# GpSimd rounds h to bf16 and a DMA transpose turns it per chunk; first norm folded into a centred Wq; x2 in a ring of six; task lists reordered

## What was changed

- ScalarE still rounds h; GpSimd takes the constant off and writes bf16 `hq`; one DMA transpose per chunk (128 x 1024, bf16) fills `hqT`. The eight TensorE transposes of `hq_T` and ScalarE's copy of 128 x 1024 are gone, with the half bank that they used. A new h enters `bank67` after `s_hr` of the chunk before and `s_out` of the one before that; the output of chunk c is written after h of chunk c+1 has been rounded.
- First norm: TensorE transposes x itself; Wq is centred once (its column means taken off), and ScalarE multiplies q by 1/std while it copies q out of PSUM, in two pieces of 128 columns. GpSimd's `norm1` is gone.
- Variance and root of the first norm of chunk r and of the second norm of chunk r-4 are one instruction each (four columns instead of two).
- x2 lies in a ring of six buffers; the DMA copy `keep` is gone.
- The lists of all five engines are reordered, with other lags; the last lag is 8 instead of 9.

```diff
             def turn_hq(c):                                   # SP, in place of keep
+                sp.wait_ge(s_hq, c.number + 1)
+                if c.has(2):
+                    sp.wait_ge(s_out_ps, c.number - 1)
+                sp.dma_start(hqT[:, c.slot].rearrange("p t j n -> p (t j) n"), hq[:, c.slot].rearrange("p t f -> p (t f)"),
+                             transpose=True).then_inc(hq_turned[c.slot], 16)
...
-                for task, lag in ((store, 9), (load_res, 3), (load_x, 0), (load_ctx, 0), (keep, 6)):
+                for task, lag in ((load_x, 0), (load_res, 4), (turn_hq, 7), (load_ctx, 0), (store, 8)):
...
+            def variances(r):                                 # POOL
+                cols = r.columns()
+                if r.first:
+                    pool.wait_ge(s_mv1, r.number + 1)
+                if r.late:
+                    pool.wait_ge(s_mv2, r.number - BEHIND + 1)
+                pool.tensor_scalar(var[:, r.slot, cols], mv[:, r.slot, cols, 1], LN_EPS, None, ALU.add).then_inc(s_var, 1)
+                if r.late:
+                    pool.tensor_scalar(neg_m2[:, r.slot], mv[:, r.slot, NT:2 * NT, 0], -1.0, None, ALU.mult).then_inc(s_neg_m2, 1)
+            def roots(r):
...
+                pool.tensor_tensor(rstd[:, r.slot, cols], var[:, r.slot, cols], neg_half[:, cols], ALU.pow).then_inc(s_rstd, 1)
+            def quant_h(c):
+                pool.wait_ge(s_hr, c.number + 1)
+                if c.has(2):
+                    pool.wait_ge(hq_turned[c.slot], 16 * c.turn)
+                pool.tensor_scalar(hq[:, c.slot], hr[:, c.slot], -ROUND, 1.0, ALU.add, ALU.mult).then_inc(s_hq, 1)
...
-                for task, lag in ((hit_pairs, 3), (roll_sum, 3), (near_heads, 3), (variance2, 4), (root2, 4),
-                                  (norm2, 4), (spread, 3), (round_x, 4), (variance1, 0), (quant_x, 4), (root1, 0),
-                                  (norm1, 0), (prob, 2), (hit, 2)):
+                for task, lag in ((hit_pairs, 3), (round_x, 5), (roll_sum, 3), (quant_x, 5), (near_heads, 3),
+                                  (quant_h, 7), (spread, 3), (variances, 0), (roots, 0), (norm2, 4), (prob, 2),
+                                  (hit, 2)):
...
+                dve.wait_ge(s_wq_mean, 1)                     # DVE, once
+                vec.scalar_tensor_tensor(wq_mid[:, :], bank3[:, 0:128], -1.0 / D, wq_s[:, :], ALU.mult, ALU.add).then_inc(s_wq_mid, 1)
...
-                for task, lag in ((grow, 3), (same, 3), (total, 3), (inv_total, 3), (peak2, 6), (residual, 4),
-                                  (unit2, 6), (stats2, 4), (stats1, 0), (scale2, 6), (moments2, 4), (spectrum, 2),
-                                  (conv_left_4, 5), (turn_near, 3), (conv_right_4, 5), (conv_left_5, 5), (peak1, 4),
-                                  (conv_right_5, 5), (moments1, 0), (unit1, 4), (scale1, 4), (largest, 2),
-                                  (finish, 6), (drop, 2), (lags, 2), (below, 2), (inv_below, 2), (shift, 2)):
+                for task, lag in ((drop, 3), (moments1, 1), (lags, 3), (below, 3), (peak2, 7), (inv_below, 3),
+                                  (shift, 3), (grow, 3), (unit2, 7), (same, 3), (total, 3), (scale2, 7),
+                                  (inv_total, 3), (conv_left_4, 6), (peak1, 5), (conv_left_5, 6), (unit1, 5),
+                                  (scale1, 5), (conv_right_5, 6), (conv_right_4, 6), (spectrum, 2), (stats1, 0),
+                                  (finish, 8), (residual, 4), (turn_near, 3), (stats2, 4), (largest, 2), (moments2, 4)):
...
             def q_k(c):                                       # ACT
                 act.wait_ge(s_qk_ps, c.number + 1)
-                sc.copy(qk[:, c.slot].rearrange("p n t d -> p (n t d)"), bank01[:, 1]).then_inc(s_qk, 1)
+                sc.copy(qk[:, c.slot, 1].rearrange("p t d -> p (t d)"), bank01[:, 1, TOK:2 * TOK])
+                act.wait_ge(s_rstd, c.number + 1)
+                for t in range(NT):
+                    last = sc.activation(qk[:, c.slot, 0, t], bank01[:, 1, t * D:(t + 1) * D], ACT.Copy, scale=rstd[:, c.slot, t:t + 1])
+                last.then_inc(s_qk, 1)
...
-                for task, lag in ((xc, 0), (hq_T, 5), (silu_product, 4), (silu, 4), (tanh_drop, 1), (mixed, 2),
-                                  (q_k, 0), (xq_T, 3), (q_spectrum, 0), (middle_tap_4, 3), (round_h, 4), (v, 0),
-                                  (middle_tap_5, 3)):
+                for task, lag in ((silu_product, 5), (v, 1), (silu, 5), (xc, 0), (xq_T, 4), (tanh_drop, 1), (q_k, 0),
+                                  (middle_tap_4, 4), (middle_tap_5, 4), (round_h, 5), (q_spectrum, 0), (mixed, 2)):
...
             def h_T(c):                                       # PE
...
                 if c.has(1):
-                    pe.wait_ge(s_hqT, c.number)
-                    pe.wait_ge(s_out, c.number)
+                    pe.wait_ge(s_hr, c.number)
+                if c.has(OUT_BEHIND + 1):
+                    pe.wait_ge(s_out, c.number - OUT_BEHIND)
...
             def output(c):
-                pe.wait_ge(s_hqT, c.number + 1)
+                pe.wait_ge(hq_turned[c.slot], 16 * c.turn + 16)
+                pe.wait_ge(s_hr, min(c.number + OUT_BEHIND + 1, CHUNKS))
+                if c.has(1):
+                    pe.wait_ge(s_out, c.number)
...
-                for task, lag in ((hq_T, 6), (corr, 2), (q_and_k, 1), (output, 6), (mixed, 3), (h_T, 5), (xq_T, 4),
-                                  (project, 3), (dft, 1), (hidden_4, 4), (hidden_5, 4), (values, 1), (hidden_conv, 4),
-                                  (xc_T, 0)):
+                for task, lag in ((xc_T, 0), (corr, 1), (xq_T, 4), (h_T, 5), (q_and_k, 0), (hidden_4, 4),
+                                  (hidden_5, 4), (hidden_conv, 4), (dft, 0), (mixed, 2), (values, 0), (output, 6),
+                                  (project, 2)):
```

More of the change, by code:

```diff
@@ L46 @@
 ROUND = 1.5 * 2.0 ** 23
-HALF = 1536.0
-HALF_BITS = 0x6600
 JP = 1
@@ L51 @@
 PAD = L + 2
+OUT_BEHIND = 1
+X2_RING = 6
+BEHIND = 4
 NEAR = 32 // DH
@@ L57 @@
 T_COLS = T_ROLL + DH
-LAST_LAG = 9
+LAST_LAG = 8
 def tables():
@@ L104, in has, with __init__, columns @@
         return self.number >= n
+class Round:
+    def __init__(self, number):
+        self.number, self.slot = number, number % 2
+        self.first, self.late = number < CHUNKS, number >= BEHIND
+    def columns(self):
+        return slice(0 if self.first else NT, 2 * NT if self.late else NT)
 class Step:
@@ L115, in __call__, with round @@
         return Chunk(c, c % 2, c // 2) if 0 <= c < CHUNKS else None
+    def round(self, lag):
+        r = self.step - lag
+        return Round(r) if 0 <= r < CHUNKS + BEHIND else None
 def steps(engine, step):
@@ L159, in build @@
         round_s = sb("round_s", [128, 1])
-        neg_half = sb("neg_half", [128, NT])
+        neg_half = sb("neg_half", [128, 2 * NT])
+        wq_mid = sb("wq_mid", [128, 128])
         x_in, ctx_in = sb("x_in", [128, 2, NT, D]), sb("ctx_in", [128, 2, NT, D])
@@ L165, in build @@
         st1, st2 = sb("st1", [128, 2, NT, 6]), sb("st2", [128, 2, NT, 6])
[L166 to L170, removed]
+        mv = sb("mv", [128, 2, 2 * NT, 2])
+        var = sb("var", [128, 2, 2 * NT])
+        neg_m2 = sb("neg_m2", [128, 2, NT])
+        rstd = sb("rstd", [128, 2, 2 * NT])
+        xn2 = sb("xn2", [128, 2, NT, D])
         xcT = sb("xcT", [128, 2, 2, TOK])
@@ L189, in build @@
         mixedT = sb("mixedT", [128, 2, TOK])
-        x2 = sb("x2", [128, 2, NT, D])
+        x2 = sb("x2", [128, X2_RING, NT, D])
         am1, unit1_s, scale1_s = (sb(n, [128, 2, NT]) for n in ("am1", "unit1_s", "scale1_s"))
@@ L197, in build @@
         hr = sb("hr", [128, 2, NT, F])
-        hr16 = hr[:, :, :, :].bitcast(fp16).rearrange("p s t (f w) -> p s t f w", w=2)[:, :, :, :, 0]
-        hqT = sb("hqT", [128, 2, JT, TOK], bf16)
-        x2_late = sb("x2_late", [128, 2, NT, D])
+        hq = sb("hq", [128, 2, NT, F], bf16)
+        hqT = sb("hqT", [128, 2, NT, JT, 128], bf16)
         res = sb("res", [128, 2, NT, D])
@@ L208, in build @@
         bank2, bank3 = bank
-        hqT_ps = bank67[:, 0, :].bitcast(fp16).rearrange("p (j t) -> p j t", j=JT)
         s_table, s_wqkvo, s_w12, s_conv = sem("s_table"), sem("s_wqkvo"), sem("s_w12"), sem("s_conv")
-        x_loaded, ctx_loaded, res_loaded, x2_kept, out_stored = (
-            [sem(f"{n}{i}") for i in range(2)] for n in ("x_loaded", "ctx_loaded", "res_loaded", "x2_kept", "out_stored"))
+        x_loaded, ctx_loaded, res_loaded, hq_turned, out_stored = (
+            [sem(f"{n}{i}") for i in range(2)] for n in ("x_loaded", "ctx_loaded", "res_loaded", "hq_turned", "out_stored"))
         s_const, s_wabs, s_wmean, s_wbase, s_wscale = (
@@ L219, in build @@
             sem(n) for n in ("s_wr", "s_wc", "s_wq", "s_wtap", "s_w1T_ps", "s_w2T_ps", "s_wtapT_ps", "s_weights"))
[L221 removed]
```

(93 more changed lines are left out.)

20 lines of the change are left out of this document (2 added, 18 removed).

## What the kernel has to compute

```python
# x, ctx: 64 x 64 x 128; 16 heads of 8; top 4
Q = layernorm(x) @ wq;  K = ctx @ wk;  V = ctx @ wv          # layernorm: (x - m) / sqrt(v + 1e-5)
corr = irfft(rfft(Q) * conj(rfft(K)))                        # along the 64 positions
top_vals, top_idx = top_k(corr, 4); w = softmax(top_vals)
out = sum_i w_i * roll(V, top_idx_i within the 8 of a head)
x = x + out @ wo
# feed-forward: weights rounded to -1, 0, 1; activations rounded to 8 bits per token
h = bit_linear(layernorm(x), w1)                             # 128 -> 512
h = silu(depthwise_conv1d(h))                                # 3 taps along the positions
return x + bit_linear(h, w2)                                 # act_quant(h) = round(h * 127/max|h|) * max|h|/127
```

## Baseline

| what | value |
|---|---|
| time, median of 3 | 208.5 us |
| the profiled execution | 206.27 us, span 204.5 us |
| PE busy | 175.3 us (86%) |
| DVE busy | 166.9 us (82%) |
| POOL busy | 132.2 us (65%) |
| ACT busy | 126.6 us (62%) |
| share of the last chain: PE, ACT, DVE, POOL | 71%, 8%, 7%, 6% |
| granted TensorE clock, mean | 0.964 of full speed |

### Its profile

The page is one execution under the profiler, slowest core; times in us unless marked ns, Lnnn a source line. Parts: engine busy times, 40 slices in busy tenths (PEclk is TensorE's granted clock), DMA queues, the critical chain, the costliest instruction groups (busy, mean ns, idle before and its releaser), DMA issues.

```text
span 204.5 us, 4916 instructions
## 1 busy us (share of the span) xinstructions
PE 175.3 (86%) x1420; PEld 148.5 (73%) x1420; DVE 166.9 (82%) x770; ACT 126.6 (62%) x242; POOL 132.2 (65%) x328
## 2 busy tenths in 40 slices
PE   0488877979999999999999999999999996949632
PEld 0357655868989898989898989898989784837421
DVE  1478768789999999999999999999999899673631
ACT  0323342577777777777777777777777758572821
POOL 3125788887788888888887888878884848360000
PEclk9999999999999999999999999999999999985975
DMA  5802210111112121212121212122020210101000
GB/s 147 227 8 77 56 51 26 53 55 53 53 51 80 53 80 51 80 55 77 51 80 55 80 51 79 55 79 79 5 77 3 77 55 0 55 0 51 0 26 26
DMA packets 22187, 11.83 MB, mean 58 GB/s; under 512 B 2449, under 2 KB 22033, under 8 KB 22161
## 3 DMA queue, kind: packets, MB, share of 16 engines
q1 hardware_dynamic: 22160, 11.52, 19.4%
HBM read 7.32 MB, written 2.10 MB: 46 GB/s over the span
## 4 chain that ended last, share of the span: by engine, by line
PE 71%; ACT 8%; DVE 7%; POOL 6%; issue 5%; DMA 1%; DVEq 0%; ACTq 0%; POOLq 0%
PE bank L874 11%; PE bank L900 8%; PE bank L827 8%; PE bank L889 7%; PE bank L809 6%; PE bank L850 6%; PE bank L835 5%; PE bank L908 4%; PE bank L916 4%; ACT hr L746 3%; PE bank L797 3%; PE bank L857 3%; PE bank L819 3%; ACT hqT L752 2%; PE bank L866 2%
## 5 line engine op out<-in xcount | busy, mean ns | idle before, releaser
L711 ACT ACTIVATE y<-bank,conv_bias,taps 128x256 f32<-128x256 f32 x48 | 25.8, 571 | 11.6 <-PE bank L874 10.7
L874 PE MATMUL bank<-xqT,w1T 128*128 128x256 f32 x96 | 26.4, 412 | 0.5 <-ACT xqT L701 0.5
L605 DVE SCALAR_TENSOR_TENSOR y<-bank,taps,y 128x252 f32<-128x252 f32 x48 | 21.4, 473 | 6.4 <-ACT y L711 6.4
L746 ACT ACTIVATE hr<-bank,round_s,scale_s 128x512 f32<-128x512 f32 x32 | 23.1, 779 | 3.1 <-DVE scale_s L641 3.1
L318 POOL TENSOR_TENSOR rstd<-var,neg_half 128x2 f32<-128x2 f32 x32 | 22.7, 710 | 1.7
L889 PE MATMUL bank<-xqT,w1T_tap 128*128 128x256 f32 x96 | 23.6, 382 | 0.0
L632 DVE TENSOR_REDUCE am<-bank 128x2 f32<-128x1024 f32 x16 | 19.4, 1210 | 4.8 <-PE bank L900 4.8
L874 PEld LDWEIGHTS bank<-xqT,w1T 128*128 128x128 f32 x96 | 17.6, 197 | 7.6 <-issue 4.3
L693 ACT COPY q_spec<-bank 128x512 f32<-128x512 f32 x16 | 9.4, 586 | 19.7 <-PE bank L827 19.7
L313 POOL TENSOR_SCALAR var<-mv 128x2 f32<-128x2 f32 x32 | 7.6, 236 | 21.4 <-DVE mv L471 20.1
L612 DVE SCALAR_TENSOR_TENSOR y<-bank,taps,y 128x252 f32<-128x252 f32 x48 | 20.8, 460 | 0.1
(11 more groups left out here) (94 smaller groups left out, 440.9 us busy)
## 6 DMA issues: line engine op xcount, KB each, us to landing
x_in<-in_x SPq DMA_DIRECT2D x16, 128.0 KB, 2.3
ctx_in<-in_ctx SPq DMA_DIRECT2D x16, 128.0 KB, 2.1
x_res<-in_x SPq DMA_DIRECT2D x16, 128.0 KB, 2.1
x_late<-x SPq DMA_DIRECT2D x16, 128.0 KB, 2.1
result<-res SPq DMA_DIRECT2D x16, 128.0 KB, 2.1
w_in<-in_L_ffn_w SPq DMA_DIRECT2D x2, 256.0 KB, 4.1
tab<-in_table SPq DMA_DIRECT2D x1, 232.0 KB, 3.8
wq_s<-in_L_xattn_wq SPq DMA_DIRECT2D x1, 64.0 KB, 3.3
```

The source lines that it names most:

```text
L605: last = vec.scalar_tensor_tensor(y_v[:, :, 1:L], hid[:, :, 0:L - 1], taps[:, j, 0:1], y_v[:, :, 1:L], ALU.mult, ALU.add)
L711: last = sc.activation(y[:, c.slot, j], hid_tile(j), ACT.Identity, bias=conv_bias[:, j:j + 1], scale=taps[:, j, 1:2])
L746: last = sc.activation(hr[:, c.slot, t], bank67[:, t], ACT.Identity, bias=round_s[:, 0:1], scale=scale2_s[:, c.slot, t:t + 1])
L874: last = mm(hid_tile(j), w1T[:, j], xqT[:, c.slot, :, 1:L + 1], start=True, stop=True)
```

## Timing with the edit

Change in run time: -4.7%.

| what | before | after |
|---|---|---|
| time, median of 4 runs each | 208.23 us (207.41 to 208.88) | 197.89 us (197.81 to 198.46) |
| ratio, 95% interval | | 0.953 (0.948 to 0.958) |
| span of the profiled execution | 204.5 us | 196.1 us |
| one full step | 10.20 us | 9.52 us |

The kernel before has two levels of its own, near 206.5 and 208.5 us, and its profiled execution, 206.27 us, is of the lower one: so the two traces stand 8.4 us apart and the medians 10.3, and against its medians in three later sets of runs, 206.6 to 208.3 us, the gain is 8.7 to 10.4.

The account below looks back on a forecast made before the run. TensorE was taken to bound full steps, with VectorE's 9.75 us the next floor; 208.5 us less 3.6 (steps), 1 to 2 (start) and 3 (drain), plus 4 (last chunk), gave about 204.5 us, range 198 to 211 (8 chances in 10).

Parts of the forecast that it names:

- the full steps: Middle of the kernel: 0.3 us less in each of some twelve full steps, 3.6 us in all.
- TensorE is the bound of a step, and the transposes are 0.48 us of it: Middle of the kernel: TensorE bounds the 10.20 us step; removing eight transposes of h takes off 0.48 us, leaving 9.72.
- VectorE's 9.75 us busy become the floor, steps of about 9.9 us: Middle of the kernel: VectorE loses no work, so its 9.75 us bound a step; small waits make it about 9.9 us.
- The start gives 1 to 2 us: Start of the kernel: the first transposes no longer wait for the norm, a gain of 1 to 2 us.
- The drain gains 3 us because the next h no longer waits for the output before it: Drain: the next h no longer waits for the output before it, a gain of perhaps 3 us.
- The last chunk loses 3 to 5 us: Last chunk: 2.0 us on GpSimd and a 3 to 6 us DMA replace transposes and copy, losing 3 to 5 us.
- GpSimd stays near 8.3 us a step: Full steps: GpSimd loses one power and the first norm, gains a 2.0 us pass, staying near 8.3 us, below the floor.
- The strongest way to slower is that the turn comes late or the lists make an engine wait: Full steps: late rounding and DMA, or VectorE waiting, cost 0.8 us a step, about 215 us; slower by over 0.5%: 0.25.

## Afterwards

### Why the prediction was right in direction and too small by more than half

The forecast was 204.5 us, in 198 to 211; measured were 197.89 us, just below the range, and 10.3 us of gain where 4.0 were forecast. The main cause of the gain: TensorE bounds the full steps, and the turn of the rounded h by the DMA takes its eight transposes off TensorE and the copy of them off ScalarE, which in the drain stood between one chunk's rounding and the next chunk's SiLU. With the turn put back on TensorE, and all else as in the changed kernel, the time is 209.7 us, the steps are 10.13 us instead of 9.52, and four steps of the drain 38.2 us instead of 32.2.

Term by term, by the two traces, with the SiLU of chunk 2, 11 and 15 as marks between start, full steps, drain and last chunk: the full steps were to give 3.6 us over twelve and gave 6.1 over nine; the drain was to give 3 and gave 5.8; the last chunk was to lose about 4 and lost 1.5; the start was to give 1 to 2 and lost 1.9. Three terms were too pessimistic by 7.8 us together, and the start was too hopeful by 3.4; that the forecast stands nearer to the measured time than its terms do is luck.

- **"TensorE is the bound of a step, and the transposes are 0.48 us of it": right.** Their starts lie 0.46 us before the next group's. Eight more matmuls of 128x128 in the changed kernel (0.41 us) made its steps 0.41 us longer. But the step lost 0.68 us and not 0.48: the prediction put the other groups of TensorE at no change, and they became 0.2 us shorter together. Why is open; the changed kernel's task lists without the DMA turn give only 0.07 us of the 0.68.
- **"VectorE's 9.75 us busy become the floor, steps of about 9.9 us": wrong, and the step whose mechanism failed.** The steps became 9.52 us, below that floor, and VectorE was busy 9.42 us of them (84.80 us in nine). With two of VectorE's statistics instructions left out of each step, its busy time fell by 3.1 us over nine steps and the steps stayed at 9.52 us. The busy time of one list order was no floor for another: over the nine steps it was 87.4 to 95.0 us in all six kernels with the task lists of the kernel before (the old lists), that kernel with 87.78 among them, and 84.8 to 85.3 us in the three with the changed kernel's lists (the new lists) and all of VectorE's work, also where the turn was back on TensorE and a step 10.13 us long (85.26). The instructions did not become shorter to match, as their durations add up to about 115.6 us before and 114.5 after; neighbours' recorded times overlap more in the new order. Why they do is not shown. So the full steps gave 0.68 us each instead of 0.3.
- **"The start gives 1 to 2 us": wrong.** The first transposes did come earlier (5.21 instead of 6.30 us), but q then waited for the centred Wq and its scaling: TensorE began the first Fourier products at 11.90 us against 12.24. Most of the loss appears with the new lists, where the SiLU has lag 5 instead of 4; it was not separated from the merged root and the ring. The first SiLU started at 43.30 us before and at 46.52 in the changed kernel, at 45.64 with the new lists and the turn on TensorE, and at 43.79 with only the fold of the first norm put into the old lists, a kernel that measured 1.002 times the kernel before. By chunk 2 the changed kernel was 1.9 us behind.
- **"The drain gains 3 us because the next h no longer waits for the output before it": the size and the reason were off.** The four steps of the drain gave 5.8 us. The kernel with the turn put back does not wait for that output either, and its drain is as long as before (38.2 against 38.0 us). What left the drain is the transposes and ScalarE's copy of them, 1.02 us each time: from the rounding of one chunk to the next SiLU it was 3.6 us before, 2.1 after and 3.4 with the turn put back. The granted clock over these steps was 0.91 before and 0.95 after; how much of the 5.8 us is clock was not separated.
- **"The last chunk loses 3 to 5 us": mis-sized.** It lost 1.5 us, as GpSimd's pass took 1.05 us, not the 2.0 us scaled from a two-input operation, and the DMA 2.8 us, not 3 to 6, a figure for which the prediction gave no row.
- **"GpSimd stays near 8.3 us a step": mis-sized, without effect.** It fell to 7.35 us (66.19 us in nine steps). The merged root of four columns takes 1.04 us, not the 0.71 us of two, so merging saves 0.4 us and not 0.7.
- **"The strongest way to slower is that the turn comes late or the lists make an engine wait": the mechanism is real, only not in this kernel.** The DMA turn alone put into the old lists gave 289.9 us with GpSimd's pass a step late, and 232.5 us with it in the right step; all parts of the change in the old lists gave 286.0 and 214.6 us. The new lists without the DMA turn gave 209.7 us. The gain needs both: the order alone pays nothing, with the transposes in the one place that was tried, and the DMA turn, in the old orders that were tried, costs time.

How large the part of the ring of six and of the merged root is on its own was not tried in the new lists; in the old ones fold, merged root and ring together were worth 1.3 us a step. VectorE's wait for the copy of x2, up to 2.5 us at a time, is gone with them. How good the old order could become with other places for the new tasks stays open.

### What to carry to other kernels

Find the engine that bounds a step by adding to it and by taking from its rival, not by busy shares: an engine that is 99% busy bounded nothing here, and 0.41 us on the other one cost 0.41 us a step. An engine's busy time belongs to the order of its list, and is no floor for another order. Moving work from the bounding engine to a longer, less loaded route (GpSimd and a DMA) paid here, where the result is asked for 7.5 us after the DMA's issue; the same route asked for too early turned a gain of 5% into a loss of 40%. When a DMA is added to a queue, look at what is issued behind it.

### What the runs showed of the hardware

- One DMA transpose of 128x1024 bf16, SBUF to SBUF, landed 2.8 us after its issue (2.7 to 4.8) in the changed kernel. Its issue mostly holds SP's queue for 1.24 us (up to 1.55), where most plain 128 KB transfers hold it for 0.41 to 0.59 us:

```profile
104.42 1.26 SPq L286 DMA_TRANSPOSE hqT<-hq  x1
105.72 0.58 SPq L275 DMA_DIRECT2D ctx_in<-in_ctx  x1
106.35 0.47 SPq L291 DMA_DIRECT2D result<-res  x1
```

  The Trainium skill, "DMA: Bandwidth & Descriptors", section "DMA Transpose (X-bar)", restricts this transpose, on the path of the ucode, to types of two bytes; the change obeys that by its bf16 `hq`, and no run here tried another type.
- GpSimd took 1.05 us for a one-input pass of 128x1024, f32 to bf16, as long as for a two-input product of 128x512 (1.04 us): half as much per element for this pair. The power took 0.71 us for two columns and 1.04 us for four.
- In one case waits on TensorE went with a lower clock. With the DMA turn a step late it was idle 38.6 of 153.8 us in the middle of the kernel, the mean granted clock there was 0.76, and the same 722 matmul instructions were busy for 115.2 us instead of 85.7. In one of its steps the clock was 1.00 (2.4 GHz) up to 132 us, and 0.50 (1.2 GHz) from 134 to 138 us, behind a wait of 4.2 us. With the pass in the right step TensorE was idle 19.5 of 110.2 us, and the clock stayed at 1.00.
- A recorded busy time of VectorE depends on the order of its instructions. Over nine steps it was 87.78 us in the old order (421 instructions) and 84.80 us in the new one (419), while the durations of the single instructions add up to 115.6 and 114.5 us, so neighbours are recorded as overlapping.
